# A windowed-attention network on one core: the row-maximum DMAs move from GpSimd's queue to SyncE's

## The chip, the core and the metric

One core of a Trainium2 chip runs the whole network as one program. The metric is the device time of the program in microseconds. The engines are TensorE (PE, with its weight loads shown apart as PEld), VectorE (DVE), ScalarE (ACT), GpSimd (POOL) and SyncE (SP). SP computes nothing here: it waits on semaphores and issues DMAs, strictly in the order in which its queue is written. POOL does vector work and, before the change, also issues some small DMAs.

## What is computed

Three transformer layers on four images of 16x16 tokens and 192 channels, then a Fourier layer. Each layer does layer norm, attention with relative positions, a projection, a second norm and a gelu MLP. Layers 0 and 2 have 12 heads of 16 channels and windows of 14x14 (so padded), layer 1 has 12 heads of 48 channels over the whole 16x16 image.

```python
attn = jnp.einsum('bqc,bkc->bqk', q * scale, k)
rel_h = jnp.einsum('bhwc,hkc->bhwk', r_q, Rh)
rel_w = jnp.einsum('bhwc,wkc->bhwk', r_q, Rw)
attn = attn.reshape(-1, WIN, WIN, WIN, WIN) + rel_h[..., None] + rel_w[..., None, :]
attn = jax.nn.softmax(attn.reshape(-1, N, N), axis=-1)
out = attn @ v
```

## The kernel before

Everything of the attention of one head h is one long contraction. The operands are the tiles QA and KA, at most 128 rows deep, which hold q and k in two parts of float32r (QHL, KHL: high and low part), the relative terms (REL), constant masks, and in the last two rows of QA the negated maximum of each query's scores, so that the same matmul also subtracts it. Each head goes through these steps, in the names of the code:

- `aug h`: SP copies the head's rows of QHL into QA (L696), of KHL into KA (L704) and of REL into QA (L714). In layers 0 and 2 that is one DMA each; in layer 1 there are two of each. QA and KA have a ring of slots, 6 in layers 0 and 2 and 4 in layer 1, so `aug h` first waits until the scores of head h - ring are done.
- `max h`: TensorE computes the scores once without the last two rows, VectorE reduces them to a negated maximum (L1067) and splits it into HL.
- `maxT h`: TensorE transposes HL (L1264), VectorE copies the result to NR (L1091, semaphore `maxT_done`), and POOL moves NR into the last two rows of QA with a DMA (L818): one DMA of 8 KB in layer 1, two DMAs of 6.1 KB and 1.9 KB in layers 0 and 2. They are called the row DMAs here, and row h is the one (or the pair) of head h. 60 of them are issued in all.
- `scores h`: TensorE waits for row h (`max_row_at`), computes the scores again, now with all 128 rows, and ScalarE takes the exponential into PT (L922).
- `pv`: TensorE multiplies PT with V.

q, k and REL come in chunks: 6 heads per chunk in layers 0 and 2 (2 chunks), 2 heads per chunk in layer 1 (6 chunks). QHL, KHL and REL hold one chunk, so whoever writes the next chunk first waits for all `aug` copies of the chunk before (`chunk_read`): POOL's split of k or q (L792 to L796), VectorE's split of q, and ScalarE's first REL of the chunk (L902).

All engines walk the same list of steps, written by the functions `windowed_attention` (layers 0 and 2) and `whole_attention` (layer 1), and each takes from it the steps that it has a part in. In layers 0 and 2 the list has `maxT 0, aug 4, maxT 1, aug 5, maxT 2, maxT 3, aug 6, aug 7, aug 8, maxT 4, aug 9, maxT 5, aug 10, maxT 6, aug 11, maxT 7`, and then the other maxT. In layer 1 it runs in pairs of heads, pair 0, 2, 4 and so on by the first head: during pair 0 come `aug 4, aug 5, maxT 2, maxT 3`, during pair 2 `maxT 4, aug 6, aug 7, maxT 5`, during pair 4 `maxT 6, aug 8, aug 9, maxT 7`, during pair 6 `maxT 8, aug 10, aug 11, maxT 9`. After the last heads comes the step `weights`, in which SP loads the MLP's weights W1 and W2, and then the next layer's WQKV (L641). They wait only for the copies of the last chunk, so they are issued as soon as SP comes to them. Before the change SP waits for no maximum at all.

Of the kernel before, what the change touches and what calls it, by code (L numbers as in the profile page):

```python
# [27 lines left out]
NB, IMG, C = 4, 16, 192  # L28
# [10 lines left out]
HALF_IN = INNER // 2  # L39
# [3 lines left out]
FIRST_EDGE = NB * INNER  # L43
# [366 lines left out]
def _build(nc, ctx, io, out):  # L410
# [29 lines left out]
    for L in LAYERS:  # L440
        n = L.index
        m = {}
# [52 lines left out]
    def per(f):  # L495
# [38 lines left out]
              for r in range(SLOTS)]  # L534
# [4 lines left out]
    maxT_done = count("maxT_done", [HEADS] * 3 + [0])  # L539
    max_row_in = [count(f"max_row_in{p}", per(lambda L: HALF * L.max_dmas), 16)  # L540
                  for p in (0, 1)]
# [83 lines left out]
    def raw(ap):  # L625

        return ap.bitcast(F32) if ap.dtype == F32R else ap
# [4 lines left out]
    def _(sp):  # L632
# [46 lines left out]
        for L, step, h, u, bank in all_steps():  # L679
            n, m = L.index, mem[L.index]  # L680
            if step == "aug":
                s, c, i = h % L.ring, h // L.per_chunk, h % L.per_chunk
# [7 lines left out]
                if L.pads:  # L690
                    moves = [(m["QA"][0:3 * hd, 0, s, :], m["QHL"][mine, :, :])]
                else:
                    moves = [(m["QA"][0:2 * hd, 0, s, :], m["QHL"][mine, :, :]),
                             (m["QA"][0:hd, end, s, :], m["QHL"][mine, 0, :])]
# [17 lines left out]
                             (m["QA"][L.rel_row:L.mask_row, 1, s, :], m["REL"][i::L.per_chunk, 1, :])]  # L712
                for dst, src in moves:
                    sp.dma_start(raw(dst), raw(src)).then_inc(aug_in[s].sem, 16)  # L714
            elif step == "weights":

                for wait in chunk_read(L, L.chunks - 1):
                    sp.wait_ge(*wait)
                sp.dma_start(m["W1"][:, :, :], io[f"w1_{n}"]).then_inc(mlp_in.sem, 16)
                sp.dma_start(m["W2"][:, :, :], io[f"w2_{n}"]).then_inc(mlp_in.sem, 16)  # L720
            elif step == "proj" and h == 0 and u == 0:

                if n + 1 < len(LAYERS):

                    sp.wait_ge(*rw_done.at(n, 2 * L.chunks - 1))
                    load_wqkv(n + 1)
            elif step == "ln" and h == 1 and u == 1:

                sp.wait_ge(*x_mid.at(n, TILES - 1))
                if n + 1 == len(LAYERS):  # L730
                    for dst, src in ((FW[:, :, :], io["fwd"]), (GI[:, :, :, :], io["inv"]),
                                     (WS[:, :, :, :, :], io["ws"]), (SB1[:, :, :], io["sb1"]),
                                     (SB2[:, :, :, :], io["sb2"].partition_broadcast(MT))):
                        sp.dma_start(dst, src).then_inc(spectral_in.sem, 16)
                else:
                    load_columns(n + 1)
                    load_constants(LAYERS[n + 1])
            elif step == "down" and h == TILES - 1 and n + 1 < len(LAYERS):
                sp.wait_ge(*x_end.at(n, TILES - 1))
                load_proj(n + 1)  # L740
# [8 lines left out]
    def _(pool):  # L749
# [30 lines left out]
        for L, step, i, u, bank in all_steps():  # L780
            n, m = L.index, mem[L.index]
# [16 lines left out]
            elif step == "turn" and i == 0 and L.pads:  # L798

                pool.wait_ge(*xt_done.at(n, 2 * u + 1))  # L800
                for k in range(2):
                    for dst, src in zip(by_window(m["XP"][:, k, :]), by_place(image(XT[:, k, :]))):
                        ins = nc.gpsimd.tensor_copy(dst[:, 2 * u:2 * u + 2], src[:, 2 * u:2 * u + 2])
                ins.then_inc(xp_done.sem, 1)
                if u:
                    pad_values_of(L)
            elif step == "maxT":

                h, s, p = i, i % L.ring, i % 2
                row = m["QA"][L.max_row:L.rows, L.tiles - 1, s, :]  # L810
                pool.wait_ge(*maxT_done.at(n, h))
                if L.pads:
                    moves = [(row[:, 0:FIRST_EDGE], m["NR"][0:4 * NB, p, 0:HALF_IN]),
                             (row[:, FIRST_EDGE:], m["NR"][4 * NB:, p, :])]
                else:
                    moves = [(row, m["NR"][:, p, :])]
                for dst, src in moves:
                    nc.gpsimd.dma_start(raw(dst), raw(src)).then_inc(max_row_in[p].sem, 16)  # L818
            elif step == "divide":
                for k in range(2):  # L820
                    pool.wait_ge(*sums_inv.at(n, 2 * i + k))
                    o = m["OT"][:, i, k * 512:(k + 1) * 512]
                    nc.gpsimd.tensor_tensor(o, OS[:, k, :], o, ALU.mult).then_inc(o_done.sem, 1)
            elif step == "ln" and i == 1:

                if n and u == 0:
                    pool.wait_ge(*columns_at(n))
                pool.wait_ge(*xn_done.at(n, TILES + 4 * u + 3))
                for t in range(4 * u, 4 * u + 4):
                    ins = nc.gpsimd.tensor_tensor(X[:, t, :], X[:, t, :], B2[n][:, :], ALU.add)  # L830
                ins.then_inc(x_biased.sem, 1)
            elif step == "down" and i == 0 and n + 1 < len(LAYERS):
                prepare(LAYERS[n + 1])
# [654 lines left out]
```

## Time and profile before

| | |
|---|---|
| time before, median of 3 runs | 662.39 us (658.73 to 665.60) |
| profiled execution, its own time | 665.60 us |
| span of the profiled execution | 663.8 us |
| PE busy, share of the span | 581.6 us, 88% |
| DVE, ACT, POOL busy | 299.0, 221.1, 154.6 us |
| matmuls waiting for row DMAs (QA<-NR) | 24.5 us in 10 waits |
| POOL's 60 issues of row DMAs | 35.0 us, 585 ns each |
| TensorE's mean granted clock | 0.906 of 2.4 GHz |
| SP's queue: 20990 packets, 53.20 MB | 34.1% of the 16 DMA engines |
| POOL's queue: 1920 packets, 0.32 MB | 0.4% |

The span runs from the first to the last instruction; 1.8 us of the execution's time lie around it. A granted clock of 1.00 is 2.4 GHz, 0.50 is 1.2 GHz. Layer 0's attention runs from about 33 to 144 us, layer 1's from about 200 to 390, layer 2's from about 468 to 578; the last 60 us are layer 2's MLP and the Fourier layer.

### The profile page before, as it was taken

How to read it: one execution, taken by the hardware profiler on the slowest of the kernel's cores; microseconds unless marked ns; L12 is line 12 of the kernel's file. 1: busy time of each engine (PE TensorE's matmuls, PEld its weight loads, DVE VectorE, ACT ScalarE, POOL GpSimd, SP SyncE). 2: the span in 40 equal slices, each digit the busy share in tenths (PEclk: the TensorE clock that was granted, in tenths of full speed). 3: DMA queues.
4: the chain of work that ended last, by engine and by line, in shares of the span. 5: the costliest groups of instructions: out<-in, count | busy, mean ns of one | idle time of the engine just before them, and what ended most of it. 6: DMA issues, size and time to landing. Idle time of an engine off the chain costs nothing.

```text
span 663.8 us, 9874 instructions
## 1 busy us (share of the span) xinstructions
PE 581.6 (88%) x3696; PEld 425.6 (64%) x3696; DVE 299.0 (45%) x824; ACT 221.1 (33%) x437; POOL 154.6 (23%) x239
## 2 busy tenths in 40 slices
PE   7977875799999989899997998989878886999997
PEld 5737663573766667576675694766567655755777
DVE  3756673552132353435555443135576655610133
ACT  4214452524143025234342415143144445242020
POOL 7004221203004044053352207001041222030021
PEclk9997676887998999899999899998985877999999
DMA  6981545004313426625545305400924530020001
GB/s 163 211 185 28 136 87 149 2 1 110 76 40 85 90 73 139 140 74 109 131 101 119 96 1 124 100 18 27 191 51 95 110 85 3 1 61 0 1 0 48
DMA packets 22956, 54.14 MB, mean 82 GB/s; under 512 B 5842, under 2 KB 11578, under 8 KB 22814
## 3 DMA queue, kind: packets, MB, share of 16 engines
q1 hardware_dynamic: 20990, 53.20, 34.1%
q0 software_dynamic: 1920, 0.32, 0.4%
q8 instruction: 30, 0.49, 0.3%
q14 instruction: 16, 0.13, 0.1%
HBM read 10.94 MB, written 0.79 MB: 18 GB/s over the span
## 4 chain that ended last, share of the span: by engine, by line
PE 65%; DVE 11%; DMA 9%; SPq 7%; issue 3%; ACT 2%; POOL 2%; DVEq 0%; POOLq 0%; ACTq 0%
PE PS L1171 63%; DMA QA<-NR 6%; DVE NM L1067 4%; DMA QA<-REL 2%; SPq L704 2%; PE PS L1187 2%; SPq L696 1%; SPq L714 1%; DMA PT<-in_qm 1%; SPq L653 1%; ACT REL L902 1%; DVE HL L1080 1%; DVE OT L1104 1%; POOL KHL L796 1%; DVE OT L1102 1%
## 5 line engine op out<-in xcount | busy, mean ns | idle before, releaser
L1067 DVE TENSOR_REDUCE NM<-PS 98x2 f32<-98x392 f32 (+2 forms) x192 | 105.4, 569 | 98.8 <-PE PS L1171 97.0
L1171 PE MATMUL PS<-QA,KA 128*98 128x196 f32 (+2 forms) x480 | 103.0, 331 | 28.1 <-DMA QA<-NR 24.5
L922 ACT ACTIVATE PT<-PS 98x392 f32<-98x392 f32 (+2 forms) x192 | 94.3, 520 | 94.5 <-PE PS L1171 90.3
L1171 PE MATMUL PS<-KA,QA 126*98 126x196 f32 (+3 forms) x432 | 100.9, 333 | 15.0 <-DVE NM L1067 12.1
L1171 PEld LDWEIGHTS PS<-QA,KA 128*98 128x98 f32 (+2 forms) x480 | 80.3, 218 | 41.5 <-DMA QA<-NR 27.6
L1171 PEld LDWEIGHTS PS<-KA,QA 126*98 126x98 f32 (+3 forms) x432 | 68.7, 203 | 41.0 <-DVE NM L1067 21.2
L818 POOL DMA_DIRECT2D QA<-NR x60 | 35.0, 585 | 214.8 <-DVE NR L1091 214.8
L1171 PE MATMUL PS<-XT,W 96*128 96x512 f32 x144 | 66.6, 618 | 3.4 <-issue 3.4
L1171 PE MATMUL PS<-XT,WQKV 96*96 96x512 f32 x128 | 62.9, 623 | 5.3 <-issue 4.1
L1171 PE MATMUL PS<-PT,V 128*32 128x196 f32 (+2 forms) x672 | 58.1, 400 | 0.0
L1171 PE MATMUL PS<-W,HT 128*128 128x192 f32 x288 | 48.7, 328 | 4.7 <-ACT HT L943 4.7
L1171 PEld LDWEIGHTS PS<-W,HT 128*128 128x128 f32 x288 | 46.6, 190 | 9.6 <-ACT HT L943 9.6
L1054 DVE TENSOR_TENSOR REL<-PS,REL 32x512 fp32r<-32x512 f32 (+5 forms) x64 | 28.5, 480 | 50.6 <-ACT REL L902 50.6
L1171 PEld LDWEIGHTS PS<-XT,W 96*128 96x128 f32 x144 | 27.9, 198 | 35.9 <-issue 35.2
L1129 DVE TENSOR_TENSOR X<-X,PS 128x192 f32<-128x192 f32 x24 | 8.5, 353 | 81.3 <-PE PS L1171 81.3
L902 ACT ACTIVATE REL<-PS 32x512 fp32r<-32x512 f32 (+5 forms) x64 | 25.0, 430 | 56.7 <-PE PS L1171 55.2
L943 ACT ACTIVATE HT<-PS,COL 128x512 f32<-128x512 f32 x36 | 24.0, 685 | 53.4 <-PE PS L1171 53.4
L1171 PEld LDWEIGHTS PS<-XT,WQKV 96*96 96x96 f32 x128 | 20.5, 170 | 28.5 <-issue 28.3
L1171 PEld LDWEIGHTS PS<-PT,V 128*32 128x32 f32 (+2 forms) x672 | 27.7, 135 | 16.0 <-issue 3.1
L1171 PE MATMUL PS<-QD,RB 96*32 96x64 f32 x384 | 35.1, 253 | 1.5 <-DVE NR L1091 1.5
L1171 PEld LDWEIGHTS PS<-QD,RB 96*32 96x32 f32 x384 | 30.9, 117 | 6.7 <-DVE NR L1091 2.8
L1171 PE MATMUL PS<-WP,OT 128*128 128x192 f32 x192 | 32.0, 328 | 0.0
(97 smaller groups left out, 667.7 us busy)
## 6 DMA issues: line engine op xcount, KB each, us to landing
QA<-QHL SPq DMA_DIRECT2D x36, 192.0 KB
KA<-KHL SPq DMA_DIRECT2D x24, 228.0 KB
QA<-REL SPq DMA_DIRECT2D x24, 224.0 KB
QA<-QHL SPq DMA_DIRECT2D x12, 384.0 KB
KA<-KHL SPq DMA_DIRECT2D x12, 384.0 KB
KA<-PT SPq DMA_DIRECT2D x12, 380.0 KB
W<-in_w SPq DMA_DIRECT2D x6, 576.0 KB, 5.8
QA<-REL SPq DMA_DIRECT2D x24, 128.0 KB
```

Of the source, the lines that this page charges most:

```text
L653: sp.dma_start(raw(m["KA"][L.rel_row:L.rows, 0, s, :]), m["KC"]).then_inc(aug_const.sem, 16)
L696: sp.dma_start(raw(dst), raw(src)).then_inc(aug_in[s].sem, 16)
L704: sp.dma_start(raw(dst), raw(src)).then_inc(aug_in[s].sem, 16)
L818: nc.gpsimd.dma_start(raw(dst), raw(src)).then_inc(max_row_in[p].sem, 16)
L902: ins = nc.scalar.activation(dst, src, ACT.Copy)
L922: nc.scalar.activation(dst, src, ACT.Exp).then_inc(probs_done.sem, 1)
L943: nc.scalar.activation(m["HT"][:, i, u * 512:(u + 1) * 512], PS[:, bank, :], L.gelu, bias=COL[n][:, b1:b1 + 1]).then_inc(gelu_done.sem, 1)
L1054: ins = nc.vector.tensor_tensor(lo, src, hi.bitcast(F32), ALU.subtract)
L1067: nc.vector.tensor_reduce(dst, src, AX.X, ALU.max, negate=True).then_inc(max_done.sem, 1)
L1129: nc.vector.tensor_tensor(X[:, i, :], X[:, i, :], PS[:, bank, 0:C], ALU.add).then_inc(x_end.sem, 1)
L1171: return nc.tensor.matmul(dst, lhsT, rhs, start=start, stop=stop, skip_group_check=loose)
L1187: last = nc.tensor.transpose(PS[0:CK, bank + k, t * 128:(t + 1) * 128], XN[:, 4 * u + t, k * CK:(k + 1) * CK], IDN[:, :])
```

## The change

The step `maxT` is taken out of POOL's program and put, with the same wait and the same DMAs, into SP's. No tile, size, semaphore or step of another engine is changed.

```diff
--- before.py
+++ after.py
@@ -712,6 +712,18 @@
                              (m["QA"][L.rel_row:L.mask_row, 1, s, :], m["REL"][i::L.per_chunk, 1, :])]
                 for dst, src in moves:
                     sp.dma_start(raw(dst), raw(src)).then_inc(aug_in[s].sem, 16)
+            elif step == "maxT":
+
+                s, p = h % L.ring, h % 2
+                row = m["QA"][L.max_row:L.rows, L.tiles - 1, s, :]
+                sp.wait_ge(*maxT_done.at(n, h))
+                if L.pads:
+                    moves = [(row[:, 0:FIRST_EDGE], m["NR"][0:4 * NB, p, 0:HALF_IN]),
+                             (row[:, FIRST_EDGE:], m["NR"][4 * NB:, p, :])]
+                else:
+                    moves = [(row, m["NR"][:, p, :])]
+                for dst, src in moves:
+                    sp.dma_start(raw(dst), raw(src)).then_inc(max_row_in[p].sem, 16)
             elif step == "weights":
 
                 for wait in chunk_read(L, L.chunks - 1):
@@ -804,18 +816,6 @@
                 ins.then_inc(xp_done.sem, 1)
                 if u:
                     pad_values_of(L)
-            elif step == "maxT":
-
-                h, s, p = i, i % L.ring, i % 2
-                row = m["QA"][L.max_row:L.rows, L.tiles - 1, s, :]
-                pool.wait_ge(*maxT_done.at(n, h))
-                if L.pads:
-                    moves = [(row[:, 0:FIRST_EDGE], m["NR"][0:4 * NB, p, 0:HALF_IN]),
-                             (row[:, FIRST_EDGE:], m["NR"][4 * NB:, p, :])]
-                else:
-                    moves = [(row, m["NR"][:, p, :])]
-                for dst, src in moves:
-                    nc.gpsimd.dma_start(raw(dst), raw(src)).then_inc(max_row_in[p].sem, 16)
             elif step == "divide":
                 for k in range(2):
                     pool.wait_ge(*sums_inv.at(n, 2 * i + k))
```

TensorE, VectorE and ScalarE have the same instructions in the same order as before. What changes is what stands between what on POOL and on SP. On POOL at the second chunk of layer 0, before the change (KHL<-OT is the split of k, whose wait is `chunk_read`):

```order
L818 DMA QA<-NR 2x8x98 [waits maxT_done]
L818 DMA QA<-NR 2x2x120
L792 CAST KHL<-OT 96x1216 [waits aug_in4,aug_in5,aug_in3,k_done,aug_in2,pad_keys,aug_in1,aug_in0]
L795 CAST KHL<-KHL 96x1216 [waits k_hi]
L796 ISA
L796 TENSOR_TENSOR KHL<-OT,KHL 96x1216
L818 DMA QA<-NR 2x8x98 [waits maxT_done]
L818 DMA QA<-NR 2x2x120
```

Row 1 stood behind the split there; now no row DMA is left on POOL. On SP in layer 0, after the change, from the copies of head 8 on:

```order
L696 DMA QA<-QHL 48x1x1024 [waits q_lo,scores_psum]
L704 DMA KA<-KHL 48x1x1216 [waits k_lo]
L714 DMA QA<-REL 56x1x1024 [waits rw_done,rh_done]
L726 DMA QA<-NR 2x8x98 [waits maxT_done]
L726 DMA QA<-NR 2x2x120
L696 DMA QA<-QHL 48x1x1024 [waits q_lo,scores_psum]
```

The NR rows are row 4: it now comes behind the copies of heads 6, 7 and 8, and the copies of head 9 behind it. At the end of the same layer SP has, before the change:

```order
L714 DMA QA<-REL 56x1x1024 [waits rw_done,rh_done]
L719 DMA W_0<-in_w_0 96x1536 [waits aug_in3,aug_in4,aug_in2,aug_in5,aug_in1,aug_in0]
L720 DMA W_0<-in_w_0 128x1152
L641 DMA WQKV<-in_wqkv 96x3456 [waits rw_done]
L673 DMA RB<-in_rb 96x124 [waits x_mid]
```

and after it, with rows 10 and 11 as the last of five pairs of row DMAs ahead of the weights:

```order
L726 DMA QA<-NR 2x8x98 [waits maxT_done]
L726 DMA QA<-NR 2x2x120
L726 DMA QA<-NR 2x8x98 [waits maxT_done]
L726 DMA QA<-NR 2x2x120
L731 DMA W_0<-in_w_0 96x1536 [waits aug_in3,aug_in4,aug_in2,aug_in5,aug_in1,aug_in0]
L732 DMA W_0<-in_w_0 128x1152
L641 DMA WQKV<-in_wqkv 96x3456 [waits rw_done]
```

So the 2.4 MB of weights no longer overtake the maxima. In layer 1 SP has, after the change, between the copies of head 5 and those of head 6:

```order
L714 DMA QA<-REL 32x1024 [waits rw_done,rh_done]
L714 DMA QA<-REL 32x1024
L726 DMA QA<-NR 2x8x128 [waits maxT_done] x3
L696 DMA QA<-QHL 96x1x1024 [waits q_lo,scores_psum]
L696 DMA QA<-QHL 48x1024
```

These are rows 2, 3 and 4: rows 2 and 3 are behind all copies of heads 4 and 5, and the first copies of head 6 now wait for the maximum of head 4. The same pattern follows for rows 5 and 6, 7 and 8, and 9 to 11.

## Rows read from the trace of the kernel before

**Rows 1.** Timeline of TensorE, layer 0: start, us, line, operation, count, [idle before].

```profile
57.77 0.62 PE L1171 MATMUL PS<-QA,KA 128*98 128x196 f32 x4 [2.78 <-DMA QA<-NR]
...
77.89 0.65 PE L1171 MATMUL PS<-QA,KA 128*98 128x196 f32 x2 [0.22 <-DMA QA<-NR]
...
110.21 0.65 PE L1171 MATMUL PS<-QA,KA 128*98 128x196 f32 x2 [7.17 <-DMA QA<-NR]
```

**Rows 2.** Timeline of POOL, layer 0 (L818 issues the rows).

```profile
50.31 1.20 POOL L792 CAST KHL<-OT 96x1216 fp32r<-96x1216 f32 x1 [5.53 <-DMA QA<-REL]
...
55.55 2.64 POOL L818 DMA_DIRECT2D QA<-NR  x4
68.77 1.12 POOL L818 DMA_DIRECT2D QA<-NR  x2 [10.59 <-DVE NR L1091]
```

**Rows 3.** Timeline of SP's DMA issues, end of layer 0's attention.

```profile
99.14 0.42 SPq L641 DMA_DIRECT2D WQKV<-in_wqkv  x1
```

**Rows 4.** Row DMAs by tile NR, issues in 55.5 to 58.5, then 100 to 102.

```profile
DMA to landing us min/median/max: 1.6/1.9/2.0
...
DMA to landing us min/median/max: 8.0/8.6/9.1
```

**Rows 5.** Timeline of layer 0: VectorE's copy into NR, ScalarE's first REL of chunk 1.

```profile
48.82 0.26 DVE L1091 CAST NR<-PS 20x120 fp32r<-20x120 f32 x1
...
52.08 0.65 ACT L902 ACTIVATE REL<-PS 84x448 fp32r<-84x448 f32 x2 [0.42 <-PE PS L1171]
```

**Rows 6.** DMA issues of SP by form: count, KB of each.

```profile
QA<-QHL SPq DMA_DIRECT2D x36, 192.0 KB
KA<-KHL SPq DMA_DIRECT2D x24, 228.0 KB
QA<-REL SPq DMA_DIRECT2D x24, 224.0 KB
```

**Rows 7.** Stretches of layer 1; the last three columns are PEclk, DMA share, GB/s.

```profile
285.00:299.60 14.60, 14.12 (x121) 10.67 (x119) 5.93 (x11) 5.12 (x9) 6.84 (x6) 1.00 0.32 83
299.60:311.00 11.40, 11.05 (x61) 6.97 (x58) 6.61 (x14) 5.08 (x9) 1.36 (x2) 1.00 0.72 151
301.00:308.00 7.00, 6.65 (x35) 3.97 (x35) 5.08 (x12) 3.18 (x6) 0.56 (x1) 1.00 1.02 217
```

**Rows 8.** Same columns, two stretches in which TensorE had the lower clock.

```profile
269.90:273.10 3.20, 3.20 (x16) 1.70 (x12) 0.69 (x1) 0.00 (x0) 0.42 (x1) 0.50 0.94 225
363.20:368.70 5.50, 5.44 (x25) 5.23 (x25) 1.72 (x4) 1.79 (x3) 0.34 (x1) 0.50 0.69 199
```

**Rows 9.** Timeline of SP's DMA issues, layer 1.

```profile
268.78 1.12 SPq L714 DMA_DIRECT2D QA<-REL  x2
...
273.14 2.13 SPq L714 DMA_DIRECT2D QA<-REL  x2
...
299.62 1.13 SPq L714 DMA_DIRECT2D QA<-REL  x2
```

**Rows 10.** Timeline of TensorE, layer 1.

```profile
275.97 0.70 PE L1171 MATMUL PS<-QA,KA 128*128 128x256 f32 x4
...
310.62 0.64 PE L1171 MATMUL PS<-QA,KA 128*128 128x256 f32 x4
...
363.26 1.23 PE L1171 MATMUL PS<-QA,KA 128*128 128x256 f32 x4 [3.88 <-DMA QA<-NR]
```

**Rows 11.** Timeline of POOL, layer 1.

```profile
296.52 0.60 POOL L818 DMA_DIRECT2D QA<-NR  x1 [5.19 <-DVE NR L1091]
...
310.20 1.04 POOL L792 CAST QHL<-QD 96x1024 fp32r<-96x1024 f32 x1 [6.32 <-DMA QA<-REL]
...
349.63 0.60 POOL L818 DMA_DIRECT2D QA<-NR  x1 [3.88 <-DVE NR L1091]
```

**Rows 12.** Timeline of TensorE, layer 2.

```profile
513.71 0.65 PE L1171 MATMUL PS<-QA,KA 128*98 128x196 f32 x2
...
540.39 0.65 PE L1171 MATMUL PS<-QA,KA 128*98 128x196 f32 x2 [2.54 <-DMA QA<-NR]
```

## The prediction

> **What bounds the kernel now.** TensorE does: it is busy 88% of the span, so I read its timeline first, looking for places where it stands still, and then the queues of those that it waits for. Its largest single cause of standing still is a matmul that waits for a row DMA. In layer 0 the reader sees this at scores 1, which start at 57.77 after 2.78 us of idleness, hardly at scores 4 (77.89, 0.22 us), and worst at scores 8 (110.21, 7.17 us) [rows 1]. Then POOL's timeline says why row 1 is late: POOL first stands in the split of k, which starts at 50.31 only when the copies of chunk 0 have landed, and issues rows 1 and 2 from 55.55 on [rows 2]; VectorE had copied row 1 to NR at 48.82 [rows 5]. Row 8 is late for another reason. POOL issued it on time, but the 2.4 MB of weights had been issued just before, the last of them at 99.14 [rows 3], and a row DMA issued at 100 to 101 took 8.0 to 9.1 us to land, against 1.6 to 2.0 us when nothing else moves [rows 4].
>
> The second thing to see is the traffic that SP issues, because that is the queue that the rows join. In layer 1 the copies of one pair of heads keep all 16 DMA engines full: share 1.02, 217 GB/s [rows 7].
>
> **A rule against the change.** The two numbers of [rows 4] say that a queue of its own did not protect the rows: 9.1 us beside heavy traffic. The Trainium skill (DMA: Bandwidth & Descriptors, Queues, rings and completion order) says that each DMA engine goes round between the queues that have work, a packet at a time. By it the rows would give up a fair share by joining SP's queue, and every row behind copies would lose the whole backlog; measured against [rows 4] the share was not worth much, so the loss is less than the rule makes it. The same page of the Trainium skill (Issuing engine by pattern) calls SP's way the faster one for plain copies, which would take a few tenths of a microsecond off each wait. The sum below uses neither.
>
> **How I price a row on SP.** It is issued when SP reaches it and lands behind whatever SP has issued before. The backlog drains at 217 GB/s [rows 7]. From first issue to last landing there is a fixed part besides: from REL of head 6 at 299.62 [rows 9] to the cast on POOL that waits for head 7's copies at 310.20 [rows 11] are 10.6 us, in which 11.4 x 151 = 1.72 MB move [rows 7], that is 7.9 us at 217; 2.7 remain. The other bound is the 1.9 us of a lone small DMA [rows 4]. I take 2.4, nearer the first because that is the same queue under load.
>
> **Layer 0, terms in us, negative is gain.**
> - *Rows 0 to 2.* SP now waits for row 1's maximum before it issues the copies of head 5: NR is ready at 49.08 [rows 5], two row DMAs take 1.1 (POOL's pair, [rows 2]; SP's price isn't shown, I take the same), so head 5's 644 KB [rows 6] start at 50.2 and land, with 3.0 of transfer and 2.4, at 55.6 instead of just before 50.31. ScalarE's first REL of chunk 1 waits for exactly that (`chunk_read`) and moves from 52.08 [rows 5] by 3.5; the exponentials behind it on ScalarE wait too, and TensorE for their banks, and VectorE's low parts of REL. On the other side the 2.78 us for row 1 vanish, since row 1 lands near 52. One stall takes the place of the other. Bounds: -2.8 (the stall only goes) and +3.5 (all of the REL delay, none of the gain); I take +0.9, as the two overlap at scores 1 and VectorE's split of q comes after both.
> - *Row 4.* Row 3 was issued at 68.77 [rows 2]; 0.9 later by the term above and 1.1 of issue gives 70.5. Only now can SP issue the copies of heads 6, 7 and 8, the first two of which it had largely issued before. They are 3 x 644 KB = 1.98 MB, 9.1 us, with 2.4: row 4 lands at 82.0, and scores 4 start then instead of 77.89: +4.1. On the way row 3 lands earlier, which is in this term.
> - *Clock after it.* The lower clock lasts some 2 us longer behind a longer stall: +1.0.
> - *Row 8.* The weights now come behind row 11. Row 8 meets an idle queue and lands before it is asked for: -7.2 [rows 1]. What hid the weights before still does: they start after row 11 and move beside scores 11, pv, the projection and the second norm; if that cover were gone they would cost 2.4 MB / 217, some 11 us.
> - *Clock after it.* After such stalls TensorE runs at 1.2 GHz for a stretch: 5.5 us after the 3.88 us stall of layer 1 [rows 8, 10]. Half of it is lost work: -2.8.
> - *Row 11.* POOL's queue step falls away at one exposed row: -0.3.
> Sum of layer 0: 0.9 + 4.1 + 1.0 - 7.2 - 2.8 - 0.3 = **-4.3**.
>
> **Layer 1.**
> - *Pair 0.* Copies of head 2 wait for rows 0 and 1 and bunch with head 3's, and ScalarE's REL of chunk 2 waits for them: +0.8 (between 0 and 1.5).
> - *Row 2, pair 2.* Its issue comes after head 5's last copy (273.14 + 2.13 = 275.3 [rows 9]). Backlog from 268.78 on [rows 9]: 7.9 + 2.4 gives a landing at 279.1; TensorE wants it at 275.97 [rows 10], where today it waits for nothing. +3.1; the lowest it can be is 275.3 + 0.5 + 1.9 = 277.7, or +1.7.
> - *Clock after it:* 5.5 us at the lower clock [rows 8], +2.8.
> - *Rows 5 and 7, pairs 4 and 6.* Copies of head 6 used to spread over 285 to 300 (83 GB/s at a share of 0.32 [rows 7]). Now they wait for row 4, issued at 296.52 + 0.6 [rows 11], and both heads go out together: 14.6 x 83 + 11.4 x 151 = 2.93 MB, 13.5 us, with 2.4 from 297.1 a landing at 313.0. Row 5 is behind them and scores 5 want it at 310.62 [rows 10]: +2.4. The lower clock after a short stall lasted 3.2 us [rows 8]: +1.6. Twice: +8.0.
> - *Row 9, pair 8.* The same two pairs later, from row 8's issue at 349.63 [rows 11]: 349.6 + 0.6 + 15.9 = 366.1 against 363.26 [rows 10]: +2.8. Maximum 10 will be late as well, but inside this. The stall was there, so no new clock term.
> - *Row 11:* -0.3. The 12 issues taken off POOL are worth nothing: it stood idle before them (5.19 us at 296.52 [rows 11]).
> Sum of layer 1: 0.8 + 3.1 + 2.8 + 8.0 + 2.8 - 0.3 = **+17.2**.
>
> **Layer 2** repeats layer 0 without WQKV. Rows 0 to 2: +0.2, as row 1's stall was longer there. Row 4: +3.3 instead of 4.1, since scores 4 begin at 513.71 without a wait and so have some cover [rows 12]. Clock +0.5. Row 8: -2.5 [rows 12], its clock -2.8, row 11 -0.3. Sum: **-1.6**.
>
> All: -4.3 + 17.2 - 1.6 = +11.3. The profiled execution took 665.6, so one like it would take 676.9. It was the slowest of the three; from the median of 662.4 the forecast is **673.7**.
>
> **Rivals.**
> 1. *Copies don't hold the rows* (a row lands 1.9 us after its issue though copies are in front). Then only the order of issue costs: layer 0 0.9 + 2.5 - 7.2 - 2.8 - 0.3 = -6.9, layer 1 0.8 + 1.7 - 0.3 = +2.2, layer 2 0.2 + 1.5 - 2.5 - 2.8 - 0.3 = -3.9; together -8.6, **653.8**, the faster side. It decides from the point where row 5 lands within 310.62. For it: rows are tiny. Against: 9.1 us in [rows 4], in a queue that was even empty. The Trainium skill's page on DMA (Queues, rings and completion order), with its ring order within one queue, would speak against it as well.
> 2. *Stalls as computed, but short*: without new stretches of lower clock (-2.8, -3.2, -1.5) and with rows 5 and 7 only just late (-3), the change is +0.8, **663**. For it: the margins are 2.4 us on a price known to 0.5.
> 3. *The bunching costs more*: maxima 6, 8 and 10 late by themselves, the clock low in all of pairs 4 to 8, +3.5 at both places of rows 0 to 2. That adds 9: **683**.
> 4. *The change does nothing*, as SP is idle most of the time and the waits sit elsewhere: 662. Against it: the order of issue has changed at every row.
>
> **How the numbers follow.** Forecast 0.52, rival 1 0.13, rival 2 0.20, rival 3 0.12, rival 4 0.03. A measurement here tells about 1%, 6.6 us, from no change. Rival 1 is faster by over 1%; rivals 2 and 4 are within; of the forecast's own range (668 to 679) a tenth lies within; rival 3 is slower. That gives 0.13, 0.28, 0.59. The range leaves out half of rival 1 and of rival 3: 656 to 685.
>
> **What would show it.** Right: TensorE idle before scores 2 of layer 1 by about 3 us and before scores 5 and 7 by 2 to 3, with 0.50 of clock behind; no wait before scores 8 of layer 0; a stall of about 5 before scores 4; ScalarE's first REL of chunk 1 near 55.6; weights issued after row 11. Wrong: rows on SP that land in 2 us beside copies, or layer 1's pairs still (349.63 - 296.52) / 2 = 26.6 us long [rows 11]. The forecast fails first if the drain is faster than 217 GB/s.

## The result and the profile after

The changed kernel takes **684.94 us** (median of 4 runs, 681.99 to 685.51), the kernel before 660.56 us beside it (4 runs). The ratio is 1.0347, with an interval of 1.0304 to 1.0391. A second measurement gave 679.49 us against 662.26, ratio 1.0315 (1.0266 to 1.0363). It is slower, by 21 to 23 us if one goes by the ratios (24.4 and 17.2 by the medians), where +11.3 was forecast. Some executions of every kernel here run at a lower granted clock and take some per cent longer, so a ratio, which leaves them out, need not be that of the medians. The profiled execution of the first measurement has a span of 688.5 us; it lies 5 us above its median, as the one of before (665.6) lies 5 us above its own of 660.56.

Where TensorE stands still is in the list of waits: engine, line, what it waited for; us in total, times, longest. L1171 is the line of nearly every matmul; four of the things that it waits for are shown. First before, then after.

```profile
PE PS L1171 <- DMA QA<-NR: 24.5, 10, 7.2
PE PS L1171 <- DVE NM L1067: 12.1, 25, 1.3
PE PS L1171 <- ACT PT L922: 3.6, 7, 1.0
PE PS L1171 <- DMA QA<-REL: 2.1, 1, 2.1
```

```profile
PE PS L1171 <- DMA QA<-NR: 19.1, 7, 7.1
PE PS L1171 <- DVE NM L1067: 16.8, 27, 2.5
PE PS L1171 <- DMA QA<-REL: 11.2, 5, 3.3
PE PS L1171 <- ACT PT L922: 10.5, 10, 3.0
```

The waits for rows became shorter, as the change meant. But 9.1 us came for copies of REL, 6.9 for ScalarE's exponentials and 4.7 for VectorE's maxima: 42.3 us became 57.6. Three of these four waits are not for a row at all. The 2.1 us for REL before are a wait ahead of layer 0's first maxima that the kernel after, which starts late (see the start-up below), does not have; all 11.2 us after are new.

**Layer 0 on TensorE** (start, us, line, operation, count, [idle before]):

```profile
61.12 0.71 PE L1171 MATMUL PS<-QA,KA 128*96 128x240 f32 x2 [2.95 <-ACT PT L922]
...
62.45 0.37 PE L1171 MATMUL PS<-QA,KA 128*98 128x196 f32 x1
69.40 0.62 PE L1171 MATMUL PS<-KA,QA 126*120 126x312 f32 x1 [2.54 <-DVE NM L1067]
...
82.46 0.42 PE L1171 MATMUL PS<-KA,QA 126*98 126x196 f32 x2 [1.00 <-DMA QA<-REL]
90.52 0.65 PE L1171 MATMUL PS<-QA,KA 128*98 128x196 f32 x2 [7.13 <-DMA QA<-NR]
...
116.81 0.39 PE L1171 MATMUL PS<-QA,KA 128*98 128x196 f32 x2
```

Against [rows 1]: scores 1 (57.77) now start at 62.45, behind a wait for the exponentials instead of one for a row; scores 4 (77.89) at 90.52, after 7.13 us for row 4; scores 8 (110.21, 7.17 us idle) at 116.81 with no wait. Why row 4 is late stands in the timeline of SP's issues:

```profile
53.02 1.38 SPq L726 DMA_DIRECT2D QA<-NR  x2
54.44 0.63 SPq L696 DMA_DIRECT2D QA<-QHL  x1
...
76.69 0.63 SPq L696 DMA_DIRECT2D QA<-QHL  x1
...
85.42 1.45 SPq L726 DMA_DIRECT2D QA<-NR  x2
...
134.05 0.34 SPq L731 DMA_DIRECT2D W<-in_w  x1
```

Head 5's copies go out at 54.44, after row 1. The copies of heads 6, 7 and 8 wait until SP has issued row 3 and go out in one bunch from 76.69 on; row 4 is issued at 85.42 and the scores that need it start at 90.52, 5.1 us later. The weights come at 134, after all rows.

What head 5's late copies do to the other engines (GpSimd, ScalarE, VectorE of after):

```profile
60.26 1.20 POOL L804 CAST KHL<-OT 96x1216 fp32r<-96x1216 f32 x1 [39.78 <-DMA QA<-REL]
...
62.77 2.76 POOL L808 TENSOR_TENSOR KHL<-OT,KHL 96x1216 fp32r<-96x1216 f32 x1
```

```profile
60.03 0.65 ACT L902 ACTIVATE REL<-PS 84x448 fp32r<-84x448 f32 x2 [4.48 <-DMA QA<-REL]
```

```profile
60.72 0.75 DVE L1054 TENSOR_TENSOR REL<-PS,REL 84x448 fp32r<-84x448 f32 x2 [5.20 <-ACT REL L902]
...
63.73 2.36 DVE L1035 CAST QHL<-XNOS 96x784 fp32r<-96x784 f32 x2
```

GpSimd's split moved from 50.31 [rows 2] to 60.26, ScalarE's first REL of chunk 1 from 52.08 [rows 5] to 60.03; 3.9 us of each lay on the timeline already before attention (see the start-up below), so 6.1 and 4.1 belong to the late copies, where 5.3 and 3.5 were forecast.

**Layer 1 on TensorE, and three stretches.** First TensorE in layer 1. Then two stretches of layer 0 (the bunch of copies and what follows scores 4) and one of layer 1, behind scores 2 (start:end, us, busy of PE, PEld, DVE, ACT, POOL with counts, then PEclk, DMA share, GB/s):

```profile
285.07 1.23 PE L1171 MATMUL PS<-QA,KA 128*128 128x256 f32 x4 [3.01 <-DMA QA<-NR]
...
320.59 0.75 PE L1171 MATMUL PS<-KA,QA 128*128 128x256 f32 x4 [2.88 <-DMA QA<-REL]
...
326.06 0.41 PE L1171 MATMUL PS<-QA,KA 128*128 128x256 f32 x2
...
354.99 0.74 PE L1171 MATMUL PS<-QA,KA 128*128 128x256 f32 x4 [0.99 <-DMA QA<-NR]
...
377.36 1.22 PE L1171 MATMUL PS<-KA,QA 128*128 128x256 f32 x4 [3.09 <-DMA QA<-REL]
```

```profile
78.00:88.30 10.30, 4.34 (x28) 3.75 (x27) 5.21 (x18) 3.41 (x7) 0.00 (x0) 0.83 0.97 189
...
90.50:96.00 5.50, 5.48 (x46) 3.22 (x50) 0.95 (x2) 1.00 (x2) 0.00 (x0) 0.50 0.23 51
```

```profile
284.80:291.00 6.20, 5.93 (x16) 3.71 (x16) 0.00 (x0) 1.62 (x3) 0.00 (x0) 0.51 0.00 0
```

Scores 2 stand still for 3.01 us and run at a clock of 0.51 behind it, as forecast; scores 5 (326.06) hardly wait, because maximum 6, one step earlier, had already waited 2.88 us for head 6's copies (320.59). Scores 7 (354.99) waited 0.99 us, and maximum 10 (377.36) 3.09. SP shows why maximum 6 is late. Its group of rows 2, 3 and 4 spans 28.26 us from 280.89 on, because the duration of a group counts the waits inside it: rows 2 and 3 were out by 283.1, and row 4 had to wait for its maximum until 308.5. Only then did SP reach head 6.

```profile
280.89 28.26 SPq L726 DMA_DIRECT2D QA<-NR  x3
309.25 1.28 SPq L696 DMA_DIRECT2D QA<-QHL  x2
```

**Step by step.** TensorE's 3696 matmuls are the same and in the same order in both kernels, so the start of the same matmul in the two timelines gives what each step added (scores 4 of layer 0: 90.52 - 77.89 = 12.63; scores 2 of layer 1: 285.07 - 275.97 = 9.10). The last column is the second profile of the changed kernel.

| step, us | forecast | first profile | second |
|---|---|---|---|
| before any row is issued (start-up) | 0 | +3.9 | +5.0 |
| layer 0: rows 0 to 2 | +0.9 | +2.9 | +3.4 |
| row 4 (row 3 early, maximum 6 and scores 4 late) | +4.1 | +5.8 | +5.5 |
| clock behind it | +1.0 | +1.0 | +0.1 |
| row 8, clock behind it, row 11 | -10.3 | -9.9 | -10.2 |
| layer 1: pair 0 | +0.8 | +1.5 | +1.4 |
| scores 2, clock behind it | +5.9 | +6.3 | +3.2 |
| pairs 4 and 6 | +8.0 | +5.6 | +4.9 |
| pair 8 to the end of attention | +2.5 | +1.8 | +0.8 |
| layer 2: rows 0 to 2 | +0.2 | +2.4 | +2.3 |
| row 4 and clock | +3.8 | +6.8 | +6.0 |
| row 8, clock, row 11 | -5.6 | -5.3 | -5.0 |
| sum without the start-up | +11.3 | +18.9 | +12.4 |

In layer 1's pair 8 the stall moved: maximum 10 waits 3.09 and 3.94 us that it did not wait before, and scores 9 wait 2.11 and 0.70 instead of 3.88. The rows leave out stretches of a few tenths of a microsecond each, and the MLP of layers 1 and 2, where the profiles differ by -2.8 and up to +3.1 us from the clock. Each column rests on one execution.

### The profile page after: what moved, and what is told of

Same layout as the page of the kernel before. It is cut to its first block, busy times and chain, and to the rows that moved or that the text cites. A ratio compares the mean times of both kernels' runs of the same rounds, so it can differ in the third digit from the quotient of the medians.

```text
span 688.5 us, 9874 instructions
## 1 busy us (share of the span) xinstructions
PE 590.2 (86%) x3696; PEld 431.0 (63%) x3696; DVE 300.5 (44%) x824; ACT 221.0 (32%) x437; POOL 119.5 (17%) x179
## 4 chain that ended last, share of the span: by engine, by line
PE 64%; DVE 13%; SPq 9%; DMA 7%; issue 4%; ACT 3%; DVEq 0%; ACTq 0%
PE PS L1171 62%; DVE NM L1067 4%; DMA QA<-NR 4%; DMA QA<-REL 3%; SPq L704 3%; SPq L714 3%; PE PS L1187 2%; SPq L696 2%; SPq L726 1%; DVE REL L1054 1%; ACT REL L902 1%; DVE OT L1104 1%; DVE HL L1080 1%; DVE OT L1102 1%; DVE QHL L1035 1%
## 5 line engine op out<-in xcount | busy, mean ns | idle before, releaser
L1171 PE MATMUL PS<-QA,KA 128*98 128x196 f32 (+2 forms) x480 | 103.8, 333 | 29.6 <-DMA QA<-NR 19.1
L1171 PE MATMUL PS<-KA,QA 126*98 126x196 f32 (+3 forms) x432 | 101.9, 336 | 28.8 <-DVE NM L1067 16.8
L1171 PEld LDWEIGHTS PS<-QA,KA 128*98 128x98 f32 (+2 forms) x480 | 80.6, 218 | 43.2 <-DMA QA<-NR 21.4
L1171 PEld LDWEIGHTS PS<-KA,QA 126*98 126x98 f32 (+3 forms) x432 | 69.5, 206 | 55.3 <-DVE NM L1067 28.2
L1171 PE MATMUL PS<-XT,W 96*128 96x512 f32 x144 | 70.0, 643 | 3.4 <-issue 3.4
L1171 PE MATMUL PS<-XT,WQKV 96*96 96x512 f32 x128 | 66.6, 654 | 4.7 <-issue 3.8
L1171 PE MATMUL PS<-PT,V 128*32 128x196 f32 (+2 forms) x672 | 56.8, 391 | 0.0
L1054 DVE TENSOR_TENSOR REL<-PS,REL 32x512 fp32r<-32x512 f32 (+5 forms) x64 | 28.4, 478 | 57.6 <-ACT REL L902 57.5
L1171 PE MATMUL PS<-W,HT 128*128 128x192 f32 x288 | 48.7, 328 | 4.7 <-ACT HT L943 4.7
L1171 PEld LDWEIGHTS PS<-W,HT 128*128 128x128 f32 x288 | 46.6, 190 | 9.6 <-ACT HT L943 9.6
L1171 PEld LDWEIGHTS PS<-XT,W 96*128 96x128 f32 x144 | 28.9, 206 | 37.6 <-issue 36.9
L823 POOL TENSOR_TENSOR OT<-XNOS,OT 128x512 f32<-128x512 f32 x18 | 22.8, 1274 | 151.2 <-DVE OT L1104 151.2
L1171 PEld LDWEIGHTS PS<-XT,WQKV 96*96 96x96 f32 x128 | 21.6, 179 | 29.3 <-issue 29.2
L1171 PEld LDWEIGHTS PS<-PT,V 128*32 128x32 f32 (+2 forms) x672 | 27.5, 132 | 15.2 <-issue 2.5
L1171 PE MATMUL PS<-QD,RB 96*32 96x64 f32 x384 | 35.1, 253 | 1.5 <-DVE NR L1091 1.5
L1171 PEld LDWEIGHTS PS<-QD,RB 96*32 96x32 f32 x384 | 30.9, 117 | 6.9 <-DVE NR L1091 2.8
L804 POOL CAST QHL<-QD 96x1024 fp32r<-96x1024 f32 x6 | 6.2, 1035 | 154.6 <-ACT QD L882 90.5
```

The lines of the kernel that those rows point to most:

```text
L1054: ins = nc.vector.tensor_tensor(lo, src, hi.bitcast(F32), ALU.subtract)
L1171: return nc.tensor.matmul(dst, lhsT, rhs, start=start, stop=stop, skip_group_check=loose)
```

## Experiments

Unless the edit says otherwise, an experiment starts from the kernel before. "Moves" means the difference of the start of the same matmul to the kernel before.

**The two halves of the change.** First, rows on SP in layer 1 alone; then in layers 0 and 2 alone. Each has a semaphore pair of its own for the rows that SP issues.

```diff
+            elif step == "maxT" and (n == 1):
+                s, p = h % L.ring, h % 2
...
+                    sp.dma_start(raw(dst), raw(src)).then_inc(max_row_sp[p].sem, 16)
...
-            elif step == "maxT":
+            elif step == "maxT" and not (n == 1):
```

> Row DMAs on SP in layer 1 alone, on POOL in layers 0 and 2. Theory A (the cost is where the rows stand in SP's order): comparing the two traces matmul by matmul, layer 1 loses 15 us of the 24, so this kernel takes about 15 us more than the kernel before, 676. Rival B (a row DMA on SP's queue costs more by itself, wherever it stands): 12 of the 60 row DMAs are here, so a fifth of 24 us, +5, 665.

Measured: 672.96 us (4 runs) against 663.19, ratio 1.0127 (1.0077 to 1.0177), so +8.4 us by the ratio. That lies between the two expectations and decides nothing alone. Layer 1 moves by 14.7 us in its profile, as theory A has it, but 3.3 of them are matmuls at a lower clock (0.62 from 240 to 249 us) around the start of scores 0, with no wait there that the kernel before does not have.

> Row DMAs on SP in layers 0 and 2, on POOL in layer 1. Theory A: layer 0 comes out at about 0 (bunched copies of heads 6 to 8 against the weights that no longer hold row 8) and layer 2 at +4, together +4, 665. Rival B: 48 of the 60 row DMAs, +19, 680. Rival C (the first 43 us of the profiled execution, 4 us longer before any row DMA, belong to the change): this kernel is at least 8 slower.

Measured: 670.42 us (10 runs) against 663.19, ratio 1.0143 (1.0072 to 1.0214). Layer 0 moves by -1.1 us (+3.4 for rows 0 to 2, +5.5 from there to scores 4, then -7.3 and -2.7 at row 8), layer 2 by +3.4. Its waits:

```profile
PE PS L1185 <- DVE NM L1081: 16.7, 27, 2.5
PE PS L1185 <- DMA QA<-NR: 13.2, 5, 4.4
PE PS L1185 <- ACT PT L936: 10.0, 9, 3.4
PE PS L1185 <- DMA QA<-REL: 7.0, 3, 3.0
```

So the longer waits for VectorE and for the exponentials (12.1 and 3.6 before) come from layers 0 and 2. The time is some 5 us above theory A's 665 and 10 below rival B's 680, and though it is 7 to 9 us slower, near rival C, its profile is not late at the start. The loss is real in both halves. Together they are 2.7%, 17.8 us, against 20.8 to 23 for the whole.

**Only the waiting, not the queue.** The rows stay on POOL; SP waits for each maximum of layer 1 at the place where the changed kernel does, and issues nothing for it.

```diff
+            elif step == "maxT" and n == 1:
+                sp.wait_ge(*maxT_done.at(n, h))
```

> The kernel before, with all row DMAs on POOL, but in layer 1 SP waits for each head's maximum at the place where the change makes it wait. Theory A says that two things cost in layer 1: the bunching of the next heads' copies (maxima 6, 8 and 10 came 3, 1 and 3 us late) and the rows standing behind copies in one queue (row 2, 3.1 us and 3.2 us of lower clock behind it). Here only the first is left: +8, 669. If the queue were all, it would be 661; if the wait were all, 676.

Measured: 671.70 us (10 runs, 662.70 to 683.47) against 663.19, ratio 1.0088 (1.0037 to 1.0139). Its profile was taken in an execution above the others (683.47), so only the steps are used: +3.2 at maximum 6, +3.1 from there to scores 5 without a wait, at a lower clock, +3.0 at maximum 10, and +12.2 in layer 1 up to scores 10; another 5 us fall on row 11 and the projection, where the weights now start. From the end of pair 0 to behind scores 2 it is 1.3 us instead of 6.3, and scores 2 do not wait. So the waits alone bring the stalls at maxima 6 and 10, and the shared queue the one at row 2. Their size changes from execution to execution: with the rows on SP in layer 1 alone, maximum 6 waited 0.16 us and scores 2 waited 4.53. How the whole loss divides is not settled: by the ratios this kernel loses 5.8 us, with the 5 us at row 11 in them, and the one with the rows on SP in layer 1 loses 8.4.

**Weights after the rows, rows on POOL.** SP waits before the weights until the last maximum is computed.

```diff
             elif step == "weights":
+                sp.wait_ge(*maxT_done.at(n, HEADS - 1))
```

> The kernel before, with all row DMAs on POOL, but SP waits for the last head's maximum before it loads W1, W2 and WQKV. Theory A: this keeps the gain of the change without its cost: 7.2 us of stall at scores 8 of layer 0 and 2.5 of layer 2 go, with the 2.7 us each that the lower clock cost behind them: -15, 645. Rival D (row 8 would be late anyway, behind the copies of heads 10 and 11): at most -3, 658. Layer 1: no change, its weights come after row 9 already.

Measured: 665.86 us (4 runs, 653.40 to 672.91) against 663.19. The runs are too far apart for a verdict on the time; the steps of the one profile show no gain, and the expectation missed. Row 8 gives its -7.3 and the clock -2.7. But the weights now leave together with row 11, and TensorE waits for that instead, in layer 0 and in layer 1 (and 4.81 us in layer 2):

```profile
127.66 2.80 PE L1172 MATMUL PS<-QA,KA 128*98 128x196 f32 x12 [7.34 <-DMA QA<-NR]
...
381.39 4.04 PE L1172 MATMUL PS<-QA,KA 128*128 128x256 f32 x16 [4.19 <-DMA QA<-NR]
```

In the second kernel it waits until that row has landed instead.

```diff
             elif step == "weights":
+                sp.wait_ge(*max_row_at(L, HEADS - 1))
```

> The kernel before, with all row DMAs on POOL, but SP loads the weights only after the last head's row has landed, not merely after its maximum is in NR. The run before this one lost again at scores 11 (7 us in layer 0, 4 in layer 2) what it had won at scores 8. Theory A: that was the same collision one row later, as the weights went out beside row 11; behind its landing both gains stand: 7.2 + 2.7 in layer 0, 2.5 + 2.6 in layer 2, -15, 646. Rival (later weights are needed later by the MLP and cost it what the rows gained): 660.

Measured: 651.18 us (4 runs) against 660.99, ratio 0.9768 (0.9650 to 0.9887). The gain of row 8 and of the clock, 9.8 us in layer 0, now holds to the end of attention; layer 2 gives 5.3. Its waits for rows are 8.2 us in 5, where before had 24.5 in 10:

```profile
PE PS L1172 <- DMA QA<-NR: 8.2, 5, 3.3
```

**Rows on SP, in an order that follows the data.** From the changed kernel: SP's list of copies and rows is reordered so that no copy stands behind a maximum that comes later than its own data. In layers 0 and 2 head 5's copies come before row 1, row 3 after head 6's and row 4 before head 8's; in layer 1 head h's copies before row h - 2. The weights stay behind row 11.

```diff
+def sp_order(steps):
+    windowed = [("aug", h) for h in range(6)] + [("maxT", h) for h in range(3)]
+    windowed += [("aug", 6), ("maxT", 3), ("aug", 7), ("maxT", 4), ("aug", 8), ("aug", 9), ("maxT", 5)]
+    windowed += [("aug", 10), ("maxT", 6), ("aug", 11)] + [("maxT", h) for h in range(7, HEADS)]
+    whole = [("aug", 0), ("aug", 1), ("maxT", 0), ("maxT", 1), ("aug", 2), ("aug", 3)]
+    for h in range(4, HEADS):
+        whole += [("aug", h), ("maxT", h - 2)]
...
-        for L, step, h, u, bank in all_steps():
+        for L, step, h, u, bank in sp_order(all_steps()):
```

> The changed kernel, all rows on SP's queue, but SP takes the copies and rows in another order: in layers 0 and 2 the copies of heads 4 and 5 ahead of row 0, of head 6 ahead of row 3, of head 7 ahead of row 4; in layer 1 each row right behind the copies of the head two further on, so that no copy waits for a maximum that comes late. Theory A (order is the cost, not the queue): layer 1 loses nothing or 1 to 2 us (before 3.9 us stood at scores 9 anyway), layers 0 and 2 keep row 8's gain and lose row 1's stall: 643 to 650. Rival B (a row on a queue full of copies is late wherever it stands): 665 to 685.

Measured: 647.40 us (4 runs) against 660.99, ratio 0.9800 (0.9723 to 0.9878); layer 1 costs +3.0 instead of +15.2.

```profile
PE PS L1189 <- DVE NM L1085: 14.4, 24, 2.7
PE PS L1189 <- DMA QA<-NR: 7.3, 7, 3.8
PE PS L1189 <- ACT PT L940: 4.3, 8, 1.0
```

57.6 us of waits are 26.0, with the same DMAs on the same queue, and no wait for REL is left. The reorder in layer 1 alone:

> The changed kernel with the order of SP mended in layer 1 alone. Theory A: layer 1's 15 us go, layers 0 and 2 stay at +4: 665 to 668, 17 under the changed kernel. Rival B: within 5 us of the changed kernel, 680 to 685.

Measured: 671.89 us (4 runs) against 660.99, ratio 1.0142 (1.0030 to 1.0255). Layer 1 costs +3.2; layers 0 and 2 keep the losses of the changed kernel. The time lies between the two expectations, nearer to theory A; the interval is wide.

**VectorE's casts.** In the changed kernel the three casts of q (L1035) take 2.5 us where they took 0.82. Both chunks' casts, by form, of before and of after (busy us, mean ns):

```profile
L1035 DVE CAST QHL<-XNOS 96x784 fp32r<-96x784 f32 x4 | 2.2, 560 | 11.2 <-ACT XNOS L882 11.2
```

```profile
L1035 DVE CAST QHL<-XNOS 96x784 fp32r<-96x784 f32 x4 | 5.5, 1376 | 13.4 <-ACT XNOS L882 13.4
```

Here GpSimd's split of k waits for VectorE's split of q, so the two cannot overlap.

```diff
                     pool.wait_ge(*pad_keys.at(n, i))
+                    pool.wait_ge(*q_lo.at(n, i))
```

> The changed kernel, but in layers 0 and 2 POOL's split of k for chunk 1 waits until VectorE has split q. In the changed kernel VectorE's three casts of q took 2.49 us beside POOL's subtraction, 0.82 before, and the matmuls behind them waited 2.54 us for VectorE. If the two engines hinder each other there: casts back to 0.8, and the step of rows 0 to 2 costs 1.7 us less in each of the two layers, 3 to 4 less in all. If the casts are slow for another reason they stay at 2.5.

Measured: 678.05 us in the one run. The largest cast is back at its old length:

```profile
L1036 DVE CAST QHL<-XNOS 96x784 fp32r<-96x784 f32 x4 | 2.2, 556 | 11.3 <-ACT XNOS L883 11.3
```

and TensorE's longest wait for a maximum falls from 2.5 to 1.3 us. From row 0 to scores 4 the move is +7.3 in layer 0 and +5.1 in layer 2 instead of +8.7 and +7.7: 4.0 us less in all. The overlap of the two engines is part of the cost of rows 0 to 2. That the late REL makes the rest is argued from the waits, not shown by a run.

**Is it the order or the queue?** The same repairs with the rows on POOL: `rows`, which holds POOL's row DMAs, is called for row 1 ahead of the split of k, the weights behind the landing of row 11. Beside it the reordered SP version again, in five rounds.

```diff
+                if L.pads:
+                    rows(L, 1)
...
             elif step == "weights":
+                sp.wait_ge(*max_row_at(L, HEADS - 1))
```

> The kernel before with all rows on POOL and both ills of its order mended there: row 1 of layers 0 and 2 goes out ahead of POOL's split of k instead of behind it, and the weights only after row 11 has landed. Theory A (order, not the queue): it comes within 1% of the kernel with the rows on SP in mended order, 643 to 651. Rival E (SP's queue is in itself the better one for rows): at least 7 us slower than that, 655 and more.

Measured: 645.60 us (6 runs, 640.26 to 647.72) against 658.00, ratio 0.9836 (0.9783 to 0.9889).

> The same kernel as the one with SP's order mended in all layers, run beside the one with the rows on POOL for a direct comparison. 645 to 650.

Measured: 646.13 us (6 runs, 642.11 to 648.47), ratio 0.9849 (0.9795 to 0.9904). The two cannot be told from each other. Both beat the kernel before by some 12 us and, going by the ratios, the changed kernel by some 30.

**Weights at once.** The reordered SP version, but W1 and W2 directly behind head 11's copies, where they start earliest.

```diff
+        weights = next(k for k, x in enumerate(out) if x[0] is L and x[1] == "weights")
+        last = max(k for k, x in enumerate(out) if x[0] is L and x[1] == "aug")
+        out.insert(last + 1, out.pop(weights))
```

> The kernel with SP's order mended, but with W1 and W2 (1152 KB) right behind the copies of head 11, ahead of the last rows. If a row on SP's queue waits for everything in front of it, row 7 of layer 0 and of layer 2 and row 9 of layer 1 land 5 to 6 us late, each with a stretch of lower clock behind: about +20, 667. If small DMAs slip past the backlog: 648, as without the edit.

Measured: 670.06 us in the one run, of which some 5 belong to a late start (below). One row per layer is late behind the weights, row 7 in layers 0 and 2 (5.23 and 5.06 us) and row 9 in layer 1; in layers 0 and 1:

```profile
105.14 0.65 PE L1192 MATMUL PS<-QA,KA 128*98 128x196 f32 x2 [5.23 <-DMA QA<-NR]
...
371.46 1.22 PE L1192 MATMUL PS<-QA,KA 128*128 128x256 f32 x4 [10.41 <-DMA QA<-NR]
```

**The changed kernel again**, for the part that no row explains.

> The changed kernel once more, beside the kernel before in five rounds, on whatever chip this is. Placing the same matmul in the two first profiles gave 19.5 us for the steps around the rows and some 4.5 to 5 for stretches that hold no row (the start-up above all, +3.9 in that one execution). The two halves run alone gave ratios of 1.0127 and 1.0143, together 1.027. If the start-up is chance of that execution, the fresh profile begins attention level with the kernel before (within 1 us at the first row), its row steps again sum to 18 to 21, and the ratio is near 1.03 (about 678 to 680 for a before of 659). If the start-up belongs to the change, the fresh profile is again 3 to 5 us late before any row is issued and the ratio is 1.035 or more.

Measured: 679.49 us (6 runs) against 662.26 (11 runs), ratio 1.0315 (1.0266 to 1.0363). Neither alternative came out whole. The fresh profile is again late before any row, by 5.0 us; the steps around the rows sum to about 12, not 18 to 21. The difference to the first profile is in layer 1, +10.4 instead of +15.2:

```profile
284.43 0.73 PE L1171 MATMUL PS<-QA,KA 128*128 128x256 f32 x4 [1.67 <-DMA QA<-NR]
...
315.61 0.74 PE L1171 MATMUL PS<-KA,QA 128*128 128x256 f32 x4 [1.67 <-DMA QA<-REL]
```

Scores 2 waited 1.67 us instead of 3.01 and ran at full clock behind it (four matmuls in 0.73 us instead of 1.23): the 3 us of low clock did not come. Of the start-up this much is seen. ScalarE's first operation waits for the table COL, which lands 0.5 us later (before, then after):

```profile
5.80 0.20 ACT L851 ACTIVATE WARM<-EPS 128x2 f32<-128x2 f32 x1 [3.77 <-DMA COL<-in_col]
```

```profile
6.27 0.20 ACT L851 ACTIVATE WARM<-EPS 128x2 f32<-128x2 f32 x1 [4.25 <-DMA COL<-in_col]
```

VectorE's first normalisation (L996) needs what ScalarE makes of it and starts at 6.99 instead of 6.51. There it meets GpSimd, which writes 20 small memsets without a gap from 6.31 on. Its four operations, before and after, minimum, median and maximum in ns, and the last of the memsets after:

```profile
L996 DVE TENSOR_SCALAR XNOS<-X,MV,RSTD x4: 390/396/399, 6.5 to 7.5; 128x192 f32<-128x192 f32 x4
```

```profile
L996 DVE TENSOR_SCALAR XNOS<-X,MV,RSTD x4: 360/368/1847, 7.0 to 9.3; 128x192 f32<-128x192 f32 x4
```

```profile
8.60 0.12 POOL L778 MEMSET V<- 128x12 f32 x1
```

The first of the four took 1847 ns and ended at 8.83, just behind the last memset (8.72). TensorE then stands for 2.67 us (3.10 in the second profile) ahead of the first transposes and runs the first projections at a low clock. From 12 to 25 us, before and after:

```profile
12.00:25.00 13.00, 11.72 (x83) 8.21 (x81) 7.72 (x18) 6.04 (x14) 2.18 (x9) 1.00 0.74 177
```

```profile
12.00:25.00 13.00, 12.08 (x24) 5.12 (x25) 3.91 (x11) 5.14 (x8) 4.08 (x15) 0.61 0.65 156
```

By the same matmuls the first transposes are 1.9 us late and the work of 25 us is 6.2 late; 2.3 come back by 43 us, as the kernel before waits there for copies of REL and the late one does not. That leaves the 3.9.

No instruction that the change touches runs there. Of the 14 profiles taken, four show a late first transpose: both of the changed kernel, the one with GpSimd's extra wait, and the one with early weights; the two of the reordered kernel and the half with layers 0 and 2 don't. VectorE's first operation divides them without exception: in the ten it starts between 6.51 and 6.78 us and takes 378 to 548 ns, in the four between 6.84 and 7.47 and takes 1364 to 1936 ns, to 8.77 to 8.84, where the row of memsets ends. A few tenths of a microsecond at its start decide over some 4 us. Why it starts late in these four, and whether that is tied to a program or chance, is open.

## Why the prediction was right in direction and low in size

*What bounds.* Right: TensorE's waits decide, and SP's order of issue sets them. Rival 1 fell: rows did not land in 2 us behind copies. Row 4 of layer 0, issued at 85.42, let its scores start at 90.52. The measured 684.94 is twice as far from no change as the forecast and less than 0.1 us inside the end of its range, 685, so that it lies inside is luck; the second measurement, 679.49, lies well inside. Rival 3 (683) named two things that came, maxima 6, 8 and 10 late by themselves and more at rows 0 to 2; its low clock through all of pairs 4 to 8 did not come.

*Rows 0 to 2* (+0.9 and +0.2, measured +2.9 and +2.4). This step failed, in its last part. It took the REL delay and the vanished wait for row 1 as overlapping, with VectorE's split of q behind both at its old price. Up to scores 1 that held: a wait of 2.95 us for the exponentials (61.12) took the place of the 2.78 for row 1, and scores 1 moved by 4.68, of which 3.9 are the start-up, so by 0.8. What the sum left out comes one wait later. The matmuls at 69.40 waited 2.54 us for VectorE, where they had waited 0.65, and this makes the other 2. VectorE's casts came later and took longer: the largest took 2.23 us, since it started at 63.73, within GpSimd's subtraction (62.77 to 65.53); before, the casts started at 56.55, after that subtraction had ended. The experiment that keeps the two apart gave 0.9 us of it back up to scores 2 of layer 0.

*Row 4* (+4.1 and +3.3, measured +5.8 and some +5.3). The mechanism was right, a size was off. From the bunch's first copy to scores 4 the prediction had 11.5 us (70.5 to 82.0), 9.1 of transfer and 2.4 fixed; it took 13.8 (76.69 to 90.52). Hardly anything moved before 78.0, the 1.98 MB of the three heads had moved by about 88.3, at 189 GB/s and not at the 217 of [rows 7], and the scores started 2.2 us behind that: 10.3 of transfer and 3.5 fixed. Both parts of the price were too low.

*Row 8, its clock and the weights.* Right to 0.4 us: -9.9 against -10.3 in layer 0, and -5.3 against -5.6 in layer 2. The weights were hidden behind row 11.

*Layer 1* (+17.2, measured +15.2 and +10.4). Right in kind, not in each place. Scores 2 waited 3.01 us at a forecast of 3.1, with 3.2 us of clock behind it, and in the second profile 1.67 and none. For pairs 4 and 6 the prediction put stalls of 2.4 us at rows 5 and 7, each with 1.6 of clock, +8.0 in all; it was +5.6 and +4.9. In pair 4 the stall stood one step earlier, at maximum 6 (2.88), which the prediction named only in rival 3, and scores 5 did not wait. In pair 6 it was split between maximum 8 (0.93) and scores 7 (0.99). With the waits and no row on SP the stall at maximum 6 was still there (+3.2), and so was the one at maximum 10. Behind row 2 the bunching costs mainly through the copies, and rows behind them add little.

*What the sum left out.* The medians differ by 24.4 and 17.2 us. The steps around the rows and the start-up make 18.9 + 3.9 = 22.8 and 12.4 + 5.0 = 17.4. So the start-up, in which the prediction had no term, is some 4 of the missing microseconds if other runs of the kernel have it as both profiles do, which isn't shown; the rest of what is missing in the first measurement are the terms above. That 17.4 meets 17.2 is partly luck too, as the profile of before that both sums start from lies 5 us above its median. And the 12.4 of the second profile is near the forecast of 11.3 only because misses cancel: layers 0 and 2 came out 8 us worse than forecast, mostly at rows 0 to 2 and row 4, and layer 1 some 7 better.

## What to carry over

An engine that only issues DMAs waits in order: put each wait at the place in its queue where its data comes, and nothing behind it that could already go. Moving small DMAs from one issuing queue to another changed nothing that could be measured once both orders were right (645.60 and 646.13 us); the order was worth some 5% (ratios of 1.0315 and 0.9849), of which the late start of the changed kernel may be a part. Where the large load and the small DMAs go through different queues, the load belongs behind the landing of the last small DMA that TensorE waits for, not behind its issue (a wait of 7.34 us at row 11 of layer 0 against 0.36). In one queue the issue was enough: in the changed kernel the weights follow row 11 at once, and its scores waited 0.19 us.

## What the chip showed that was not expected

- **VectorE beside GpSimd.** The cast of 96x784 took 2227 ns when it started 0.96 us into GpSimd's subtraction, and ended 0.43 us after it (65.96 and 65.53); in the kernel before the form's mean was 560 ns. The three casts of layer 0 in after, with minimum, median and maximum in ns:

```profile
L1035 DVE CAST QHL<-XNOS x3: 203/210/2227, 63.7 to 66.0; 96x784 fp32r<-96x784 f32 x1, 96x128 fp32r<-96x128 f32 x1, 96x112 fp32r<-96x112 f32 x1
```

  The Trainium skill (SBUF — State Buffer, Who interferes with whom) says that copies and casts of VectorE can enter a mode in which they need a port that GpSimd shares, and that whichever comes second is blocked until the first ends. The trace agrees: the cast ended only after the subtraction. The late start-up looks like the same: VectorE's first normalisation took 1847 ns instead of 390, not for one of GpSimd's memsets but through the rest of a gapless row of them.
- **A queue of its own did not protect the rows.** Rows on POOL's queue took 8.0 to 9.1 us beside the weights [rows 4], and 7.34 us of TensorE's time when the weights left with row 11. The Trainium skill (DMA: Bandwidth & Descriptors, Issuing engines are not separate DMA queues) says that all of them end on the same 16 DMA engines and interleave there. The trace agrees, with those 8.0 to 9.1 us against the 1.6 to 2.0 of a row alone [rows 4].
- **The price of an issue.** On SP the row DMAs took 602 to 1032 ns each, median 670; on POOL 542 to 972, median 576:

```profile
L726 SPq DMA_DIRECT2D QA<-NR x60: 602/670/1032, 47.1 to 580.9; - x60
```

- **A short stall can cost twice.** Behind 3.01 us of standing still the clock was 0.51 over 6 us and 3.2 us were lost; behind 1.67 us at the same place in another execution nothing was, and nothing behind the 2.88 us at maximum 6 either (four matmuls in 0.75 us).
